# A two-layer gated cross-attention kernel: value copies ahead of five exponentials, and layer 1's queries projected as tokens, copied by ScalarE and turned around the third pair's keys

## The chip, the cores and the metric

The kernel is one program that runs on all 8 cores of one Trainium2 chip. The cores do not talk to each other: each has 128 of the 1024 query rows and all keys and values of its batch. A time is the device time in microseconds (us) of the slowest core of one execution, and lower is better.

## The reference, cut to what matters

Two decoder layers, each a gated cross-attention and a gated feed-forward block. The change touches layer 1's attention only:

```
q = _split_heads(queries @ Wq.T, N_HEAD, D_KEY)        # 16 heads of 64
k = _split_heads(keys @ Wk.T, N_HEAD, D_KEY)
v = _split_heads(values @ Wv.T, N_HEAD, D_VALUE)
scores = jnp.einsum('bhqd,bhkd->bhqk', q, k) * D_MODEL ** (-0.5) + attn_bias
weights = jax.nn.softmax(scores, axis=-1)
out = jnp.einsum('bhqk,bhkd->bhqd', weights, v)
...
x = x + jnp.tanh(g_xattn[1]) * _L1_xattn_ref(_layernorm(x, axis=-1), ctx_1024, ctx_1024, fside, ...)
```

`queries` is the layernorm of x (128 rows of 256 on a core), and `keys` and `values` are the context (1024 rows of 256). What is computed stays the same: queries of 16 heads of 64 columns, keys and values of the same heads, softmax over 1024 keys.

## The kernel before, in words

Each engine has its own instruction list, written out by hand; engines meet only at semaphores. TensorE (PE) projects, scores, turns and weighs; VectorE (DVE) adds the bias and takes row maxima (`maxima`, line 1154 before); ScalarE (ACT) takes the exponentials (line 918) and most copies out of PSUM; GpSimd (POOL) splits weights into high and low parts and scales the feed-forward weights.

Layer 1 works in eight pairs of heads. For a pair TensorE projects the keys in two halves of 512 columns (line 540), and ScalarE takes the high part (`high_keys1`, line 1000) and VectorE the low part (line 1249). The scores of a pair are twelve matmuls (`scores1`, line 618) into the PSUM tensor `ps_s`, whose two halves hold head 0 and head 1 of the pair. Step t of the loop over the 16 heads (`attention1`) turns the probabilities of head t by eight transposes (`turn_probs`, line 557), and between them stand the work of pair t/2+1 and the values and keys of later pairs, as the tables `FILL`, `MIDST` and `LATE` say. `bank_of` names the PSUM bank in which a unit of values ("V", quad, part) or keys ("K", pair, half) lands. Units in `IN_PS_S` (values of steps 3, 5, 7, 9, 10 and 13) use the first bank of `ps_s`, which is also the scores' own, so the next `scores1` waits with `free("s")` until ScalarE has copied those values (line 1025). The last quad of values counts also for `weigh_values` of head pair 6 (line 669), which waits for all of `v1out`.

Before the loop come the "early" units: keys of pairs 0, 1 and 2 (`early_keys`), values (`early_values`), and the query projection (line 835). `meanwhile1` stands between the scores of pair 0 and of pair 1. `scores1(1)` waits for both maxima of pair 0, since it overwrites their scores in `ps_s`; `scores1(0)` waits for the low parts of the keys and of the queries (`low_queries1`, line 1343, which waits for `high_queries1`, line 1045).

`largest(m, half)` (line 1259) is a reduction over half of a feed-forward matrix for its quantization scale; it does not depend on the attention.

Of the kernel before, what the change touches and what calls it, by code (L numbers as in the profile page):

```python
# [6 lines left out]
ACT = mybir.ActivationFunctionType  # L7
# [10 lines left out]
P = 128  # L18
# [3 lines left out]
DC = D // P  # L22
# [54 lines left out]
IN_PS_S = {unit for t in (3, 5, 7, 9, 10, 13) for unit in FILL[t] if unit[0] == "V"}  # L77
# [21 lines left out]
MIDST = [[unit for unit in units if unit[0] == "V"] for units in FILL]  # L99
# [17 lines left out]
def build(nc, x, ctxT, mask, fside, rows, cols, wq0, wk0, wv0, wo0, w_tern, wq1, wk1, wv1, wp1, w_ff, ident, out):  # L117
    loads = dict(x=x, ctxT=ctxT, mask=mask, fside=fside, cols=cols, wq0=wq0, wk0=wk0, wv0=wv0, wo0=wo0,
                 w_tern=w_tern, wq1=wq1, wk1=wk1, wv1=wv1, wp1=wp1, ident=ident)
    with ExitStack() as st:  # L120
        T = {}

        def sb(name, shape, dt=F32, stack=st):
            T[name] = stack.enter_context(nc.sbuf_tensor("t_" + name, shape, dt))
            return T[name]
# [6 lines left out]
        xnT = sb("xnT", [P, DC, P])  # L132
# [3 lines left out]
        for tile, parts in (("rows", ROWS), ("cols", COLS)):  # L136
            at = 0
# [62 lines left out]
        with ExitStack() as here:  # L200
            wq1_sb = sb("wq1", [P, DC, HEADS * DIM1], stack=here)
# [19 lines left out]
        with ExitStack() as here:  # L221
# [5 lines left out]
            v1 = sb("v1", [P, 2, KC, 4 * DIM1], stack=here)  # L227
# [16 lines left out]
        ps_t = st.enter_context(nc.psum_tensor("ps_t", [P, 2, 512], F32))  # L244
        ps_o = st.enter_context(nc.psum_tensor("ps_o", [P, 512], F32))
        ps_j = st.enter_context(nc.psum_tensor("ps_j", [P, 512], F32))

        def sem(name):
            return st.enter_context(nc.semaphore(name))

        G = {n: sem("s_" + n) for n in (
            "warm", "clock", "wk0part", "wv0hi", "wv0lo", "maskbias", "zeroed", "identbf", "tanh", "var", "sd", "xn", "xnT", "dve",
            "k0", "k0hi", "k0lo", "q0", "q0hi", "q0lo", "v0act", "v0dve",
            "y0", "res0", "turn_rec", "xint", "turn_int", "xintT", "ff0", "turn_x",
            "k1", "k1hi", "k1lo", "parthi", "parthi1", "ctxlo", "part", "q1", "q1hi", "q1lo", "j", "v1out",
            "wblkmax", "gmax", "wscale", "wover", "wsquare", "wgrid", "wfp4",
            "y1", "wturned", "centred", "xq", "turn_xq", "xqT", "gu", "silu", "hid", "hscale", "clamped", "square", "hq0", "hq1", "turn_h", "hT0", "hT1", "down",
            "final", "out")}
# [63 lines left out]
        def q1_four(q, n):  # L322

            return q[:, 4 * n:4 * n + 4, :].rearrange("p n q -> p (n q)")
# [16 lines left out]
        def early_bank(p, half):  # L341

            return ps_s[:, p, half * 512:(half + 1) * 512] if p < 2 else (ps_j, ps_o)[half][:, :]
# [158 lines left out]
        def _(pe):  # L502
# [60 lines left out]
            former = {}  # L563

            def free(name):

                if name in former:
                    pe.wait_ge(*former[name])
# [219 lines left out]
            def early_keys(p, halves=range(2), parts=range(2)):  # L788
                for half in halves:
                    if len(parts) == 2:  # L790
                        mm = project_keys1(p, half, early_bank(p, half))
                    else:
                        at, = parts
                        mm = project_keys1(p, half, early_bank(p, half), slice(256 * at, 256 * at + 256))
                    if parts[-1] == 1:
                        mm.then_inc(G["k1"], 1)
# [21 lines left out]
            for c in range(DC):  # L818
                mm = pe.matmul(ps_t[:, 1, 0:D], x_intT[:, c, :], tern[:, c, :], start=(c == 0), stop=(c == DC - 1))
# [9 lines left out]
            pe.wait_ge(G["xnT"], 2)  # L829

            for n in range(2):
                for i in range(4):
                    for c in range(DC):
                        at = (4 * n + i) * P
                        mm = pe.matmul(ps_t[:, n, i * P:(i + 1) * P], wq1_sb[:, c, at:at + P], xnT[:, c, :],  # L835
                                       start=(c == 0), stop=(c == DC - 1))
                mm.then_inc(G["q1"], 1)

            def meanwhile1():
                free("o")  # L840
                early_keys(2, (1,))
                former["o"] = G["k1lo"], 6
                early_values(2, (0, 1))

            def turned_weights(i, bank):
# [32 lines left out]
            for n in range(2):  # L878
                for j in range(2):
                    for at in range(GU_AT[n], GU_AT[n + 1], 512):  # L880
                        cols = slice(at, min(at + 512, GU_AT[n + 1]))
                        bank = gu_bank(n, j)[:, cols.start - GU_AT[n]:cols.stop - GU_AT[n]]
                        for c in range(DC):
                            mm = pe.matmul(bank, xqT[:, c, :], guT[:, j, c, cols], start=(c == 0), stop=(c == DC - 1))
# [10 lines left out]
            for half in range(2):  # L895
# [5 lines left out]
                for c in range(cols.start // P, cols.stop // P):  # L901
                    mm = pe.matmul(ps_o[:, 0:D], hT[:, c, :], dnT[:, c, :], start=(c == 0), stop=(c == FF // P - 1))
# [4 lines left out]
        def _(act):  # L907
# [94 lines left out]
            def take_early(p, halves=range(2)):  # L1002
                for half in halves:
                    act.wait_ge(G["k1"], 2 * p + half + 1)
                    high_keys1(p, half, early_bank(p, half))
            taken = [SK // (2 * P)]

            def take(unit):

                kind, n, part = unit  # L1010
                bank = banks[bank_of(L1, unit)]
                taken[0] += 1
                act.wait_ge(G["j"], taken[0])
                if kind == "K":
                    high_keys1(n, part, bank)
                elif kind == "W":
                    if n < 4:
                        dst = guT[:, n // 2, n % 2, :]
                    else:
                        dst = dnT[:, 4 * (n - 4):4 * (n - 4) + 4, :].rearrange("p c n -> p (c n)")  # L1020
                    act.activation(dst, bank.bitcast(BF16), ACT.Copy).then_inc(G["wturned"], 1)
                else:
                    if n >= 2:
                        act.wait_ge(S["l1"]["pv"], 2 * (n - 2) + 2)
                    act.activation(v1[:, n % 2, 2 * part:2 * part + 2, :].rearrange("p c n -> p (c n)"),  # L1025
                                   bank, ACT.Copy).then_inc(G["v1out"], 1)
# [13 lines left out]
            act.wait_ge(G["turn_x"], 2)  # L1040
            act.activation(xnT[:, :, :].rearrange("p c q -> p (c q)"), ps_t[:, 1, 0:D], ACT.Copy
                           ).then_inc(G["xnT"], 1)
            def high_queries1(n):
                act.wait_ge(G["q1"], n + 1)
                act.activation(q1_four(q1_hi, n), ps_t[:, n, :], ACT.Copy, scale=D ** -0.5).then_inc(G["q1hi"], 1)

            def square_weights(i):
                m, j = divmod(i, MCOLS // SUB)
                act.wait_ge(G["wover"], i + 1)
                if i >= 2:  # L1050
                    act.wait_ge(G["wgrid"], i - 1)
                act.activation(w_square[:, i % 2, :], w_raw[:, m, j * SUB:(j + 1) * SUB], ACT.Square,  # L1052
                               scale=SQUARE ** 0.5).then_inc(G["wsquare"], 1)
            take_early(1)
            high_queries1(0)
            take_early(2, (0,))
            high_queries1(1)
            exponentials(L1, 0)
            take_early(2, (1,))
            exponentials(L1, 1)  # L1060
            take(("V", 0, 2))
            for t in range(HEADS):
                for unit in LATE[t - 1] if t else []:
                    take(unit)
                copy_turned(L1, t)
                for i in QUANT[t - 2] if t >= 2 else []:
                    square_weights(i)
                if t + 2 < HEADS:
                    exponentials(L1, t + 2)
                for unit in MIDST[t]:  # L1070
                    take(unit)

            load_table(ACT.Sqrt)
            deviation()
# [24 lines left out]
        def _(dve):  # L1099
# [152 lines left out]
            def low_early(p, halves=range(2)):  # L1252
                for half in halves:
                    low_keys1(p, half, early_bank(p, half))

            def largest(m, half):

                dve.wait_ge(LD[("gate", "up", "down")[m]], 16)
                dve.tensor_reduce(wblk[:, 0, m, half * NBLK // 2:(half + 1) * NBLK // 2],
                                  blocks(w_raw[:, m, half * MCOLS // 2:(half + 1) * MCOLS // 2]), AX.X, ALU.max,  # L1260
                                  apply_absolute_value=True).then_inc(G["wblkmax"], 1)
                if (m, half) == (NMAT - 1, 1):
                    dve.wait_ge(G["wblkmax"], 2 * NMAT)
                    dve.tensor_reduce(wmax_p[:, :], wblk[:, 0, :, :], AX.X, ALU.max).then_inc(G["wblkmax"], 1)
# [76 lines left out]
            def low_queries1(n):  # L1341
                dve.wait_ge(G["q1hi"], n + 1)
                dve.scalar_tensor_tensor(out=q1_four(q1_lo, n), in0=ps_t[:, n, :], scalar=D ** -0.5,
                                         in1=q1_four(q1_hi, n).bitcast(F32), op0=ALU.mult, op1=ALU.subtract
                                         ).then_inc(G["q1lo"], 1)
# [88 lines left out]
                    if kind == "K":  # L1434
                        low_keys1(p, half, banks[bank_of(L1, (kind, p, half))])
            low_early(1)
            largest(1, 1)
            low_queries1(0)
            low_early(2, (0,))
            low_queries1(1)  # L1440
            dve.wait_ge(LD["fside"], 16)
            attention1()
# [174 lines left out]
```

## Time and profile before

| | |
|---|---|
| median of 3 runs | 189.78 us (189.75 to 189.8) |
| the profiled execution's own time | 189.72 us |
| its span, slowest core (core 6) | 187.9 us (all cores 186.1 to 187.9) |
| busy, share of that span | PE 94%, PE weight loads 78%, DVE 75%, ACT 63%, POOL 31% |
| granted TensorE clock, mean of a core | 0.998 to 1.000 of full speed |

All 8 cores have one program. Times below count from the span's start on core 6. Matmuls overlap, so the starts of neighbouring instructions say more than their durations. "The span" leaves out 1.8 us that the execution's own time includes.

### The profile page before, as it was taken

How to read it: one execution, taken by the hardware profiler on the slowest of the kernel's cores; microseconds unless marked ns; L12 is line 12 of the kernel's file. 1: busy time of each engine (PE TensorE's matmuls, PEld its weight loads, DVE VectorE, ACT ScalarE, POOL GpSimd, SP SyncE). 2: the span in 40 equal slices, each digit the busy share in tenths (PEclk: the TensorE clock that was granted, in tenths of full speed). 3: DMA queues.
4: the chain of work that ended last, by engine and by line, in shares of the span. 5: the costliest groups of instructions: out<-in, count | busy, mean ns of one | idle time of the engine just before them, and what ended most of it. 6: DMA issues, size and time to landing. Idle time of an engine off the chain costs nothing.

```text
span 187.9 us, 4482 instructions; the slowest of 8 cores (186.1 to 187.9 us)
## 1 busy us (share of the span) xinstructions
PE 176.5 (94%) x1786; PEld 147.5 (78%) x1786; DVE 140.6 (75%) x321; ACT 118.2 (63%) x208; POOL 57.7 (31%) x68
## 2 busy tenths in 40 slices
PE   7989999999989999999999999999999998988793
PEld 7657789777767789888897888978889897785682
DVE  2336798988897897883849888575848997595992
ACT  4254589998965146379456586575855786486430
POOL 8029200008435910000002635528133383300000
PEclk9999999999999999999999999999999999999999
DMA  2953869999369500000000000000004100000000
GB/s 60 196 210 79 201 178 232 235 330 303 131 195 246 232 3 0 0 3 0 2 0 3 0 0 5 0 0 3 2 0 157 70 2 3 0 3 0 0 3 28
DMA packets 4452, 14.65 MB, mean 78 GB/s; under 512 B 848, under 2 KB 1360, under 8 KB 3536
## 3 DMA queue, kind: packets, MB, share of 16 engines
q1 hardware_dynamic: 4288, 14.30, 26.7%
q8 instruction: 14, 0.23, 0.5%
q10 hardware_dynamic: 144, 0.07, 0.1%
q14 instruction: 6, 0.05, 0.1%
HBM read 11.09 MB, written 0.13 MB: 60 GB/s over the span
## 4 chain that ended last, share of the span: by engine, by line
PE 65%; DVE 20%; issue 5%; DMA 5%; ACT 3%; SPq 1%; DVEq 0%; ACTq 0%
PE ps_t L557 10%; PE ps_o L669 9%; PE ps_j L540 7%; PE ps_s L618 6%; DMA t_ctxT<-ctxT_dram 5%; DVE t_probs L1154 3%; PE ps_s L600 3%; PE ps_s L551 3%; PE ps_t L551 3%; PE ps_s L540 3%; PE ps_s L725 2%; PE ps_t L835 2%; PE ps_o L540 2%; PE ps_o L529 2%; PE ps_j L529 2%
## 5 line engine op out<-in xcount | busy, mean ns | idle before, releaser
L918 ACT ACTIVATE t_probs<-t_probs,t_negmax 128x1024 f32<-128x1024 f32 x32 | 36.8, 1150 | 17.9 <-DVE t_negmax L1154 17.8
L930 ACT ACTIVATE t_pt<-ps_t 128x512 f32<-128x512 f32 x49 | 27.4, 599 | 5.2 <-PE ps_t L557 5.0
L557 PE MATMUL ps_t<-t_ident,t_probs 128*128 128x128 f32 x224 | 30.0, 274 | 0.4 <-DVE t_pt L1174 0.4
L557 PEld LDWEIGHTS ps_t<-t_ident,t_probs 128*128 128x128 f32 x224 | 25.6, 140 | 4.6 <-issue 1.0
L456 POOL TENSOR_SCALAR t_rec_wide<-t_rec 128x128 f32<-128x128 f32 x12 | 4.7, 388 | 58.6 <-DVE t_rec L1161 26.6
L669 PE MATMUL ps_o<-t_pt,t_v 128*64 128x128 f32 (+1 forms) x416 | 21.5, 277 | 1.0 <-ACT t_v L1025 0.6
L1154 DVE CUSTOM_DVE_ANT_0 t_probs<-ps_s,t_mask_bias 128x1024 f32<-128x1024 f32 x16 | 19.4, 1219 | 3.3 <-PE ps_s L600 3.2
L669 PEld LDWEIGHTS ps_o<-t_pt,t_v 128*64 128x64 f32 (+1 forms) x416 | 16.7, 124 | 5.6 <-issue 4.2
L1154 DVE CUSTOM_DVE_ANT_0 t_probs<-ps_s,t_fside 128x1024 f32<-128x1024 f32 x16 | 19.4, 1216 | 2.0 <-PE ps_s L618 2.0
L483 POOL TENSOR_TENSOR t_w_fp<-t_w_fp,t_wblk 128x512 bf16<-128x512 bf16 x12 | 12.7, 1059 | 25.6 <-DVE t_w_fp L1396 25.6
L750 PE MATMUL ps_t<-t_clock 128*128 128x128 bf16 x218 | 14.9, 236 | 2.8 <-POOL t_clock L407 1.0
L750 PEld LDWEIGHTS ps_t<-t_clock 128*128 128x128 bf16 x218 | 14.1, 107 | 3.3 <-POOL t_clock L407 1.0
L1249 DVE TENSOR_TENSOR t_k_lo<-ps_j,t_k_hi 128x512 fp32r<-128x512 f32 x10 | 6.8, 684 | 11.2 <-ACT t_k_hi L1000 11.2
L479 POOL TENSOR_TENSOR t_w_raw<-t_w_raw,t_wblk 128x512 f32<-128x512 f32 x12 | 14.1, 1176 | 2.7 <-DVE t_wblk L1374 2.7
L600 PE MATMUL ps_s<-t_k,t_q 96*128 96x512 f32 x32 | 10.8, 424 | 0.0
L1399 DVE SCALAR_TENSOR_TENSOR t_w_raw<-t_w_square,t_w_raw 128x512 f32<-128x512 bf16 x12 | 9.4, 787 | 1.8 <-ACT t_w_square L1052 1.8
L618 PE MATMUL ps_s<-t_k_hi,t_q_hi 64*128 64x512 f32 x32 | 7.3, 440 | 1.4 <-issue 1.3
L1403 DVE SCALAR_TENSOR_TENSOR t_w_fp<-t_w_square,t_w_raw 128x512 bf16<-128x512 bf16 x12 | 8.3, 692 | 0.4
L1000 ACT ACTIVATE t_k_hi<-ps_j 128x512 fp32r<-128x512 f32 x10 | 5.9, 594 | 4.2 <-PE ps_j L540 4.2
L1052 ACT ACTIVATE t_w_square<-t_w_raw 128x512 bf16<-128x512 f32 x12 | 7.6, 637 | 1.3 <-POOL t_w_raw L479 1.3
L540 PE MATMUL ps_j<-t_ctx_hi,t_wk_hi 128*128 128x512 f32 (+1 forms) x22 | 8.4, 382 | 0.0
L540 PE MATMUL ps_j<-t_ctx_lo,t_wk_hi 128*128 128x512 f32 (+1 forms) x22 | 8.2, 375 | 0.0
(270 smaller groups left out, 435.5 us busy)
## 6 DMA issues: line engine op xcount, KB each, us to landing
t_w_raw<-w_ff_dram SPq DMA_DIRECT2D x3, 1024.0 KB, 12.3
t_k<-t_k_hi SPq DMA_DIRECT2D x16, 128.0 KB, 3.5
t_ctxT<-ctxT_dram SPq DMA_DIRECT2D x2, 512.0 KB, 9.0
t_k<-t_k_lo SPq DMA_DIRECT2D x8, 128.0 KB, 3.9
t_wk<-wk_dram SPq DMA_DIRECT2D x1, 1024.0 KB, 8.6
t_wq<-wq_dram SPq DMA_DIRECT2D x1, 1024.0 KB, 8.4
t_wv<-wv_dram SPq DMA_DIRECT2D x1, 1024.0 KB, 12.2
t_wp<-wp_dram SPq DMA_DIRECT2D x1, 1024.0 KB, 5.6
```

What stands on the lines that cost most here:

```text
L479: pool.tensor_tensor(w, w, spread(sub_blocks(3, i), SUB), ALU.mult).then_inc(G["wover"], 1)
L483: pool.tensor_tensor(blocks(sub(w_fp4, i)), blocks(sub(w_fp4, i)), spread(sub_blocks(2, i), SUB), ALU.mult).then_inc(G["wfp4"], 1)
L540: mm = pe.matmul(bank[:, cols], w, k, start=(n == 0), stop=(n == len(terms) - 1))
L551: mm = pe.matmul(bank[:, i * D:(i + 1) * D], k, w, start=(n == 0), stop=(n == len(terms) - 1))
L557: mm = pe.transpose(bank[:, i * P:(i + 1) * P], piece, eye)
L600: mm = pe.matmul(ps_s[:, t % 2, cols], q0[0:STACKED, h, p, :], k0[0:STACKED, p, cols], start=True, stop=True)
L618: mm = pe.matmul(ps_s[:, h, cols], q[rows, p, :], k[rows, slot, cols], start=(i == 0), stop=(i == len(terms) - 1))
L669: mm = pe.matmul(weighed[j * w:(j + 1) * w, :], values, pt[:, g % 2, j, c, :], start=(c == 0), stop=(c == KC - 1), skip_group_check=True)
L750: pe.matmul(bank, clock[:, :], clock[:, :], start=True, stop=True)
L918: act.activation(probs[:, t % NB, :], probs[:, t % NB, :], ACT.Exp, scale=-1.0, bias=negmax[:, n, t:t + 1], accum_out=den[:, n, t:t + 1]). ...
L930: act.activation(pt[:, g % 2, t % L.side, chunks, :].rearrange("p c q -> p (c q)"), turn_bank(L, t, half)[0], ACT.Copy).then_inc(s["copyac ...
L1154: dve.tensor_tensor_reduce(out=probs[:, t % NB, :], in0=ps_s[:, t % 2, :], in1=mask_bias[:, :] if L is L0 else fside_sb[:, :], scale=-1.0, ...
```

## The change

There are four edits.

1. `wq1` is projected with the tokens as the stationary operand: four matmuls of 512 columns instead of sixteen of 128. The result has tokens in partitions, so ScalarE copies it to SBUF (`take_tokens1`, into a part of `v1` that is still unused) and TensorE turns it back by eight 128x128 transposes, four on each side of the second half of pair 2's keys.
2. Those keys (`early_keys(2, (1,))`) move from behind the scores of pair 0 to ahead of them. ScalarE's copy of them moves ahead of the second `high_queries1` and of the first exponential.
3. In the loop ScalarE copies a value unit that lies in `ps_s` ahead of the exponential of head t+2, not behind it. This is so in the five steps 3, 5, 7, 9 and 13; in step 10 the values stand in `LATE`.
4. `largest(1, 1)` on VectorE moves from ahead of `low_queries1(0)` to behind `low_early(2, (0,))`.

```
+        q1_tokens = v1[:, 1, 0:4, :].rearrange("p c n -> p (c n)")
...
             for n in range(2):
-                for i in range(4):
-                    for c in range(DC):
-                        at = (4 * n + i) * P
-                        mm = pe.matmul(ps_t[:, n, i * P:(i + 1) * P], wq1_sb[:, c, at:at + P], xnT[:, c, :],
-                                       start=(c == 0), stop=(c == DC - 1))
-                mm.then_inc(G["q1"], 1)
+                for c in range(DC):
+                    mm = pe.matmul(ps_t[:, n, :], xnT[:, c, :], wq1_sb[:, c, n * 512:(n + 1) * 512],
+                                   start=(c == 0), stop=(c == DC - 1))
+                mm.then_inc(G["q1made"], 1)
+
+            def turn_queries1(n):
+                pe.wait_ge(G["q1tokens"], n + 1)
+                turn(ps_t[:, n, :], columns(q1_tokens[:, n * 512:(n + 1) * 512]), T["ident"][:, :]
+                     ).then_inc(G["q1"], 1)
+            turn_queries1(0)
+            free("o")
+            early_keys(2, (1,))
+            former["o"] = G["k1lo"], 6
+            turn_queries1(1)
 
             def meanwhile1():
-                free("o")
-                early_keys(2, (1,))
-                former["o"] = G["k1lo"], 6
                 early_values(2, (0, 1))
...
+            def take_tokens1(n):
+                act.wait_ge(G["q1made"], n + 1)
+                act.activation(q1_tokens[:, n * 512:(n + 1) * 512], ps_t[:, n, :], ACT.Copy
+                               ).then_inc(G["q1tokens"], 1)
...
             take_early(1)
+            take_tokens1(0)
+            take_tokens1(1)
             high_queries1(0)
             take_early(2, (0,))
+            take_early(2, (1,))
             high_queries1(1)
             exponentials(L1, 0)
-            take_early(2, (1,))
             exponentials(L1, 1)
...
+                for unit in MIDST[t]:
+                    if unit in IN_PS_S:
+                        take(unit)
                 if t + 2 < HEADS:
                     exponentials(L1, t + 2)
                 for unit in MIDST[t]:
-                    take(unit)
+                    if unit not in IN_PS_S:
+                        take(unit)
...
             low_early(1)
-            largest(1, 1)
             low_queries1(0)
             low_early(2, (0,))
+            largest(1, 1)
             low_queries1(1)
```

TensorE's list between the last early keys in `ps_j` and the values ahead of `scores1(1)`, before. Line 835 is the projection, 618 the scores of pair 0, 540 the second half of pair 2's keys:

```order
L835 MATMUL ps_t<-t_xnT,t_wq 128x128 x16
L618 MATMUL ps_s<-t_k_hi,t_q_hi 128x512 x2
L618 MATMUL ps_s<-t_k_lo,t_q_hi 128x512 x2
...
L540 MATMUL ps_o<-t_ctx_hi,t_wk_hi 128x512
L540 MATMUL ps_o<-t_ctx_lo,t_wk_hi 128x512
...
L551 MATMUL ps_j<-t_wv_hi,t_ctx_hi 128x256
```

And now, with the turning of the tokens (line 559, `t_v` is the part of `v1` that holds them), the keys at line 542 and the scores at 620:

```order
L835 MATMUL ps_t<-t_wq,t_xnT 128x512 x4
L559 MATMUL ps_t<-t_ident,t_v 128x128 x4
L542 MATMUL ps_o<-t_ctx_hi,t_wk_hi 128x512
L542 MATMUL ps_o<-t_ctx_lo,t_wk_hi 128x512
...
L559 MATMUL ps_t<-t_ident,t_v 128x128 x4
L620 MATMUL ps_s<-t_k_hi,t_q_hi 128x512 x2
L620 MATMUL ps_s<-t_k_lo,t_q_hi 128x512 x2
...
L553 MATMUL ps_j<-t_wv_hi,t_ctx_hi 128x256
```

The keys stood between the scores of pair 0 and the values; now only the values stand there.

VectorE's list ahead of the first maximum of layer 1 (line 1154, printed as ISA), before:

```order
L1249 TENSOR_TENSOR t_k_lo<-ps_s,t_k_hi 128x512 x2
L1259 TENSOR_REDUCE t_wblk<-t_w_raw 128x64
L1343 SCALAR_TENSOR_TENSOR t_q_lo<-ps_t,t_q_hi 128x512
L1249 TENSOR_TENSOR t_k_lo<-ps_j,t_k_hi 128x512
L1343 SCALAR_TENSOR_TENSOR t_q_lo<-ps_t,t_q_hi 128x512
L1154 ISA t_probs,t_negmax<-ps_s,t_fside 128x1024
```

And now:

```order
L1267 TENSOR_TENSOR t_k_lo<-ps_s,t_k_hi 128x512 x2
L1361 SCALAR_TENSOR_TENSOR t_q_lo<-ps_t,t_q_hi 128x512
L1267 TENSOR_TENSOR t_k_lo<-ps_j,t_k_hi 128x512
L1277 TENSOR_REDUCE t_wblk<-t_w_raw 128x64
L1361 SCALAR_TENSOR_TENSOR t_q_lo<-ps_t,t_q_hi 128x512
L1172 ISA t_probs,t_negmax<-ps_s,t_fside 128x1024
```

The reduction now stands between the two low parts of the queries, as the last but one piece ahead of the first maximum.

ScalarE's list in steps 3 and 4 of the loop, before. Line 918 is the exponential, 930 the copy of turned probabilities, 1025 values, 1000 keys, 1052 a square for the feed-forward weights:

```order
L930 ACTIVATE t_pt<-ps_t 128x512 x2
L918 ACTIVATE t_probs,t_den<-t_probs,t_negmax 128x1024
L1025 ACTIVATE t_v<-ps_s 128x512
L1000 ACTIVATE t_k_hi<-ps_j 128x512
L930 ACTIVATE t_pt<-ps_t 128x512 x2
L1052 ACTIVATE t_w_square<-t_w_raw 128x512
```

And now:

```order
L937 ACTIVATE t_pt<-ps_t 128x512 x2
L1032 ACTIVATE t_v<-ps_s 128x512
L925 ACTIVATE t_probs,t_den<-t_probs,t_negmax 128x1024
L1007 ACTIVATE t_k_hi<-ps_j 128x512
L937 ACTIVATE t_pt<-ps_t 128x512 x2
L1064 ACTIVATE t_w_square<-t_w_raw 128x512
```

The copy of the values out of `ps_s` and the exponential have changed places; nothing else moved in the loop.

## Rows read from the trace of the kernel before

**Rows 1.** The page: granted clock in 40 slices, and the chain's shares by engine.

```profile
PEclk9999999999999999999999999999999999999999
PE 65%; DVE 20%; issue 5%; DMA 5%; ACT 3%; SPq 1%; DVEq 0%; ACTq 0%
```

**Rows 2.** The chain that ended last: start us, us, what.

```profile
99.90 0.87 PE ps_t L557 x8
...
112.38 0.31 issue
...
144.41 1.21 DVE t_probs L1154
...
155.44 0.49 ACT t_v L1025
```

**Rows 3.** TensorE's timeline in the loop: start us, us, what, idle before and releaser.

```profile
88.58 1.04 PE L557 MATMUL ps_t<-t_ident,t_probs 128*128 128x128 f32 x8
89.55 0.50 PE L618 MATMUL ps_s<-t_k_hi,t_q_hi 64*128 64x512 f32 x2
...
98.23 0.28 PE L551 MATMUL ps_s<-t_wv_hi,t_ctx_lo 128*128 128x256 f32 x1
...
99.74 1.03 PE L557 MATMUL ps_t<-t_ident,t_probs 128*128 128x128 f32 x8
101.15 0.50 PE L618 MATMUL ps_s<-t_k_hi,t_q_hi 64*128 64x512 f32 x2 [0.38 <-issue]
...
156.07 1.97 PE L669 MATMUL ps_o<-t_pt,t_v 128*64 128x128 f32 x32 [0.64 <-ACT t_v L1025]
```

**Rows 4.** ScalarE's timeline in steps 3 and 13, same columns.

```profile
99.33 1.15 ACT L918 ACTIVATE t_probs<-t_probs,t_negmax 128x1024 f32<-128x1024 f32 x1 [1.51 <-DVE t_negmax L1154]
...
100.48 0.58 ACT L1025 ACTIVATE t_v<-ps_s 128x512 f32<-128x512 f32 x1
...
154.20 1.15 ACT L918 ACTIVATE t_probs<-t_probs,t_negmax 128x1024 f32<-128x1024 f32 x1 [0.91 <-DVE t_negmax L1154]
...
155.35 0.58 ACT L1025 ACTIVATE t_v<-ps_s 128x512 f32<-128x512 f32 x1
```

**Rows 5.** TensorE's timeline ahead of the loop.

```profile
73.71 3.81 PE L835 MATMUL ps_t<-t_xnT,t_wq 128*128 128x128 f32 x32
77.45 0.50 PE L618 MATMUL ps_s<-t_k_hi,t_q_hi 64*128 64x512 f32 x2
...
79.04 0.50 PE L540 MATMUL ps_o<-t_ctx_hi,t_wk_hi 128*128 128x512 f32 x1
...
80.53 0.28 PE L551 MATMUL ps_j<-t_wv_hi,t_ctx_hi 128*128 128x256 f32 x1
...
82.06 0.50 PE L618 MATMUL ps_s<-t_k_hi,t_q_hi 64*128 64x512 f32 x2
```

**Rows 6.** TensorE's timeline in layer 0: f32 matmuls of 512 columns.

```profile
11.39 3.67 PE L725 MATMUL ps_s<-t_ctxT,t_wk 128*128 128x512 f32 x8 [0.66 <-DMA t_ctxT<-ctxT_dram]
14.99 1.96 PE L742 MATMUL ps_t<-t_xnT,t_wq 128*32 128x128 f32 x64
```

**Rows 7.** ScalarE's timeline ahead of the loop.

```profile
75.77 0.60 ACT L1045 ACTIVATE t_q_hi<-ps_t 128x512 fp32r<-128x512 f32 x1 [1.23 <-PE ps_t L835]
76.26 0.59 ACT L1000 ACTIVATE t_k_hi<-ps_j 128x512 fp32r<-128x512 f32 x1
```

**Rows 8.** VectorE's timeline ahead of the loop.

```profile
75.29 1.21 DVE L1259 TENSOR_REDUCE t_wblk<-t_w_raw 128x64 f32<-128x1024 f32 x1
76.42 0.68 DVE L1343 SCALAR_TENSOR_TENSOR t_q_lo<-ps_t,t_q_hi 128x512 fp32r<-128x512 f32 x1
77.02 0.68 DVE L1249 TENSOR_TENSOR t_k_lo<-ps_j,t_k_hi 128x512 fp32r<-128x512 f32 x1
...
79.25 1.23 DVE L1154 CUSTOM_DVE_ANT_0 t_probs<-ps_s,t_fside 128x1024 f32<-128x1024 f32 x1 [0.38 <-PE ps_s L618]
...
80.40 1.22 DVE L1154 CUSTOM_DVE_ANT_0 t_probs<-ps_s,t_fside 128x1024 f32<-128x1024 f32 x1
```

More of the change, by code:

```diff
@@ L254, in build @@
             "y0", "res0", "turn_rec", "xint", "turn_int", "xintT", "ff0", "turn_x",
-            "k1", "k1hi", "k1lo", "parthi", "parthi1", "ctxlo", "part", "q1", "q1hi", "q1lo", "j", "v1out",
+            "k1", "k1hi", "k1lo", "parthi", "parthi1", "ctxlo", "part", "q1made", "q1tokens", "q1", "q1hi", "q1lo", "j", "v1out",
             "wblkmax", "gmax", "wscale", "wover", "wsquare", "wgrid", "wfp4",
```

## The prediction

> **What bounds the kernel now.** I read the page first, then the chain that ended last, then the timelines of TensorE, ScalarE and VectorE around the places of the change. The chain spends 65% of the span on TensorE and 20% on VectorE, and the granted clock is full in every slice [rows 1]. So a microsecond of TensorE's list in layer 1's attention is mostly a microsecond of the kernel, whether it is work or waiting. Two places of the chain in the loop are no work. The first is a wait ahead of the scores in steps 4, 6, 8 and 10: 0.38 us once, and 0.31 us three times, of which one row stands there [rows 2, 3]. The second is the values' copy of 0.49 us in the chain ahead of the weighing at 156.07, where TensorE sat idle for 0.64 us with ScalarE's `t_v` as the releaser [rows 2, 3].
>
> What ends the first kind of wait is not named by the page ("issue"), but the times name it. ScalarE's copy of the values out of `ps_s` runs from 100.48 for 0.58 us, to 101.06, and the scores start at 101.15 [rows 3, 4]. That copy stood in the queue behind an exponential which itself waited 1.51 us for VectorE and ran from 99.33 [rows 4]. The values were finished long before: their last matmul starts at 98.23 and takes 0.28 us, so 98.51 [rows 3].
>
> **Edit 3, the copies ahead of the exponentials.** In step 3 ScalarE was idle from about 97.8 to 99.33 (the 1.51 us in the bracket), and the values are there at 98.51. Copied first, they are out at 98.51 + 0.04 + 0.58 = 99.1, before the exponential can start at 99.33. The exponential is not delayed, and the scores no longer wait for the copy. What waits next? Scores of pair 3 also need the maximum of head 5, which was there when ScalarE's exponential of it started at 99.33; they come 1.4 us later. So the wait goes altogether. Its size has two readings. As idle time it is 0.38 us. From start to start, turning to scores takes 1.41 us here (99.74 to 101.15) and 0.97 us where nothing is waited for (88.58 to 89.55) [rows 3], so 0.44 us. The three other steps give 0.31 us as idle time [rows 2], and about 0.06 more by the second reading. In step 13 the exponential of head 15 waited 0.91 us for VectorE until 154.20 and the copy came at 155.35 [rows 4]. Copied ahead, the last values are out before 154.2, so the weighing loses its whole wait, 0.64 us [rows 3]. Behind it come turns of head 15, whose exponential ends at 154.20 + 1.15 = 155.35, some 2 us before TensorE reaches them, so nothing takes the place of this wait. Sum of the edit: 0.38 + 3 x 0.31 + 0.64 = 1.95 us at least, 1.95 + 4 x 0.06 = 2.2 us at most. I take 2.15.
>
> Is the gain kept? Between these steps TensorE's own list is the chain. Only from about 141 to 154 does the chain run over VectorE (one row stands for it [rows 2]); that stretch begins with keys which TensorE makes, so it moves with TensorE, and it ends in the exponential and the copy that edit 3 takes off the path. I count the gain in full.
>
> **Edits 1, 2 and 4, ahead of the loop.** These must be walked through, since a wait appears.
>
> TensorE's work: the projection took 77.45 - 73.71 = 3.74 us in 32 records [rows 5]. It now has 8 records of 512 columns. Such f32 records stand in layer 0: 8 of them from 11.39 to the next group's start at 14.99, 3.60 us [rows 6]. That saves 0.14 us. (The stretch there may hold a wait, so up to 0.3 us could be saved, and at worst nothing.) Eight transposes are added. Eight of probabilities take 0.87 us [rows 2], so four take 0.44. Net work: 0.87 - 0.14 = +0.73 us.
>
> The rule of the Trainium skill for the same thing, in "FP8 and Floating Point Precision", TensorE Precision Notes (full f32 goes four times through the array), with "TensorE: Matmul & The Clock Gate", Back-to-back issue gap (columns over 2.4 GHz plus 2.5 ns), gives 4 matmuls x 4 passes x 0.216 = 3.45 us as an estimate. By it the net work would be +0.58 us, and the sum hardly other, since the wait below is set by VectorE as well.
>
> The walk, from the same start at 73.71. TensorE has issued the projection at 77.31, and its last result is there at 73.71 + 3.67 = 77.38 [rows 6]. ScalarE copies the second tokens at 77.4, 0.60 us as its other 512-column copies, with the next one 0.49 later [rows 7], so `high_queries1(0)` starts at 77.9; the first turning (77.31 to 77.75) is done by then. It ends at 78.5. VectorE follows 0.05 later, as it did from 75.77 + 0.60 to 76.42 [rows 7, 8]. Its list is now: low queries (0.60 to the next start), low keys (0.60), the reduction (1.13, 75.29 to 76.42), low queries (0.60), and then the maximum of head 0 [rows 8]. That is 78.55 + 0.60 + 0.60 + 1.13 + 0.60 = 81.48. In between, the second high queries are ready in time: TensorE turns them at 79.24 to 79.68, ScalarE needs 0.60, so 80.4, against 80.88 when VectorE comes to them.
>
> TensorE meanwhile: keys 77.75 + 1.49 (79.04 to 80.53) = 79.24, turning 79.68, scores of pair 0 from 79.68. The maximum started 1.80 us after the scores' start before (77.45 to 79.25) [rows 5, 8], which gives 81.48 too. So the queue and the scores set the first maximum together. The second maximum starts 1.15 later at 82.63 and ends 1.22 later, at 83.85 [rows 8].
>
> Scores of pair 1 overwrite `ps_s` and wait for both maxima. Before, TensorE had keys (1.49) and values (1.53) to do between them, and came at 82.06, 0.4 us after the second maximum had ended (80.40 + 1.22 = 81.62) [rows 5, 8]. Now only the values stand there: 79.68 + 1.59 + 1.53 = 82.80, and it waits until 83.9. So a new wait of 1.1 us appears on the chain. Scores of pair 1 start at 83.9 in place of 82.06: +1.84 us, of which 0.73 is work and 1.1 the wait.
>
> Behind this point step 0 goes in its old order and with its old lists; the exponentials of heads 0 and 1 follow their maxima as before. VectorE, ScalarE and TensorE are all about 1.8 us late, and from there TensorE is the bound, so nothing takes it back. Edit 4 frees the reduction's old place, where VectorE now idles for the queries, and puts 1.13 us into the stretch ahead of the first maximum. It costs nothing extra only because the scores come no earlier than 81.48 anyway: the cover is TensorE's own delay. If the scores came earlier, it would be up to 1.1 us.
>
> **The sum.** +1.84 - 2.15 = -0.3 us. Against the profiled execution's own time, 189.72 us (span 187.9 and 1.8 around it), this gives 189.4 us. That execution lies 0.06 us under the median of the runs, 189.78.
>
> **The rivals.**
>
> First, the wait ahead of pair 1 doesn't appear, or is taken back in steps 0 to 2. This would be so if the maxima came some 1 us earlier than in my walk. Then only the work is left, +0.73 - 2.15 = -1.4 us, 188.3 us. Against it stands that the two maxima have 1.15 us from start to start and cannot start before the scores of pair 0 have ended. Chance 0.11.
>
> Second, slower: VectorE comes to the first maximum later than 81.48. Its chain is ScalarE's second token copy, the first high queries, and four pieces in a row, and it has no slack at all; every 0.1 us that any of them is late goes into the new wait. If ScalarE's second high queries come over 0.5 us later than 80.4, VectorE waits there as well. The kernel gets slower than before by over 0.2% once the front costs 2.15 + 0.38 = 2.5 us in place of 1.84, so from 0.7 us more. With 1.1 us more (one more piece of the reduction's size) it is 190.5 us. Chance 0.13.
>
> Third, the change in the loop doesn't do what it says: the waits ahead of the four scores only change their cause, for instance to the low parts of the keys or to the maxima, and only the 0.64 us of step 13 is won. Then +1.84 - 0.64 = +1.2 us, 190.9 us. Against it stands the exact meeting of copy end and scores start in all four steps, and that the maximum is there 1.4 us earlier. Chance 0.10.
>
> Fourth, the clock. Every slice of this trace is at full clock, the upper of the two levels, 2.4 GHz, and TensorE's longest gap at the end of the loop, 0.64 us, did not change it [rows 1, 3]. The new gap of 1.1 us stands behind four transposes, scores and values. If the clock fell to 1.2 GHz behind it, each us of matmuls would take two; for the 1.59 us of scores that is +1.6 us, for the 3 us up to the first turning's end and the next values it is +3, so 191 to 192.4 us. Chance 0.04, since transposes make up much of the loop at full clock.
>
> The Trainium skill, "TensorE: Matmul & The Clock Gate", Part 4: PE-mode transpose, says that transposes don't count as busy for the clock; this speaks for the fourth rival, and in the rows the clock stays full through steps that each have eight of them.
>
> **How the numbers follow.** My forecast has 0.60, the four rivals 0.11, 0.13, 0.10 and 0.04, and 0.02 is left for something slower that I don't see. 0.2% is 0.38 us, about what a measurement of this kernel can tell from no change. The forecast's own range is 188.9 to 189.9: front between +1.5 and +2.1, loop between -1.95 and -2.3. It lies across the line of 189.4, so its 0.60 splits into 0.33 faster, 0.26 within 0.2%, and 0.01 slower. With the first rival that makes faster 0.44. The second and third give 0.05 to within 0.2% in their milder forms and 0.18 to slower; with the fourth and the rest, same is 0.31 and slower 0.25. The range for 8 in 10 takes in the forecast, the mild half of the first rival and the second one: 188.6 to 190.5. It leaves out most of the third, the fourth and the hard half of the first.
>
> **What the new profile would show.** Right: on TensorE an idle stretch of about 1.1 us ahead of the scores of pair 1, released by `t_negmax` (line 1172); those scores 10.2 us after the projection's start, in place of 8.35 (82.06 - 73.71); turning to scores 0.97 us in steps 4, 6, 8 and 10; no idle time ahead of the weighing in step 14; exponentials still released by VectorE. The distance from scores of pair 1 to the last weighing would be 2.15 us shorter. Wrong: maxima that start before 81 or after 82 on this scale; a value copy that ends after VectorE's maximum is ready, so that the exponential slides; turns that wait for an exponential; a granted clock under full in steps 0 to 2; or a stretch from 141 to 154 in which VectorE's list, and not TensorE's, turns out to keep the old time.

## The result, and the profile after

| | before | after |
|---|---|---|
| median of 18 runs each, taken in turn | 189.62 us (189.15 to 191.01) | 189.22 us (188.66 to 189.65) |
| ratio of after to before | | 0.9971, 95% interval 0.9958 to 0.9984 |
| span of the profiled execution, slowest core | 187.9 us | 186.9 us (all cores 186.1 to 186.9) |

The change makes the kernel 0.29% faster, 0.55 us by the ratio (0.3 to 0.8). The page of the kernel after: the busy line, the granted clock in 40 slices, and the chain's shares by engine.

```profile
PE 175.7 (94%) x1770; PEld 144.7 (77%) x1770; DVE 141.3 (76%) x321; ACT 119.9 (64%) x210; POOL 58.0 (31%) x68
...
PEclk9999999999999999999999999999999999999999
...
PE 68%; DVE 18%; DMA 4%; issue 4%; ACT 4%; SPq 1%; DVEq 0%
```

The clock is full as in [rows 1], and the "issue" share has gone from 5% to 4%. Now the stretch ahead of the loop on TensorE, which answers to [rows 5] (start us, us, what, idle before and releaser; core 1):

```profile
73.10 3.67 PE L835 MATMUL ps_t<-t_wq,t_xnT 128*128 128x512 f32 x8
76.61 0.60 PE L559 MATMUL ps_t<-t_ident,t_v 128*128 128x128 f32 x4
76.96 0.48 PE L542 MATMUL ps_o<-t_ctx_hi,t_wk_hi 128*128 128x512 f32 x1
...
78.44 0.60 PE L559 MATMUL ps_t<-t_ident,t_v 128*128 128x128 f32 x4
78.97 0.50 PE L620 MATMUL ps_s<-t_k_hi,t_q_hi 64*128 64x512 f32 x2
...
80.56 0.39 PE L553 MATMUL ps_j<-t_wv_hi,t_ctx_hi 128*128 128x256 f32 x1
...
83.27 0.50 PE L620 MATMUL ps_s<-t_k_hi,t_q_hi 64*128 64x512 f32 x2 [1.03 <-DVE t_negmax L1172]
```

The projection takes 3.51 us now (73.10 to 76.61), turning comes on both sides of the keys, and the new wait is the bracket in the last row: 1.03 us, released by the second maximum. Scores of pair 1 start 83.27 - 73.10 = 10.17 us after the projection, in place of 8.35 [rows 5]. VectorE's list there, which answers to [rows 8]:

```profile
77.92 0.69 DVE L1361 SCALAR_TENSOR_TENSOR t_q_lo<-ps_t,t_q_hi 128x512 fp32r<-128x512 f32 x1 [3.16 <-ACT t_q_hi L1057]
78.53 0.68 DVE L1267 TENSOR_TENSOR t_k_lo<-ps_j,t_k_hi 128x512 fp32r<-128x512 f32 x1
79.13 1.21 DVE L1277 TENSOR_REDUCE t_wblk<-t_w_raw 128x64 f32<-128x1024 f32 x1
80.26 0.68 DVE L1361 SCALAR_TENSOR_TENSOR t_q_lo<-ps_t,t_q_hi 128x512 fp32r<-128x512 f32 x1
80.85 1.21 DVE L1172 CUSTOM_DVE_ANT_0 t_probs<-ps_s,t_fside 128x1024 f32<-128x1024 f32 x1
...
81.99 1.22 DVE L1172 CUSTOM_DVE_ANT_0 t_probs<-ps_s,t_fside 128x1024 f32<-128x1024 f32 x1
```

It idles 3.16 us for the queries and then runs without a gap through both maxima. In the loop, ScalarE's steps 3 and 13, which answer to [rows 4]:

```profile
99.77 0.60 ACT L1032 ACTIVATE t_v<-ps_s 128x512 f32<-128x512 f32 x1 [0.73 <-PE ps_s L553]
100.55 1.16 ACT L925 ACTIVATE t_probs<-t_probs,t_negmax 128x1024 f32<-128x1024 f32 x1 [0.18 <-DVE t_negmax L1172]
...
152.91 0.60 ACT L1032 ACTIVATE t_v<-ps_s 128x512 f32<-128x512 f32 x1
153.84 1.15 ACT L925 ACTIVATE t_probs<-t_probs,t_negmax 128x1024 f32<-128x1024 f32 x1 [0.33 <-DVE t_negmax L1172]
```

The copy stands first and the exponential still waits for VectorE behind it, 0.18 and 0.33 us, so it did not slide. TensorE beside it, which answers to [rows 3]:

```profile
100.96 1.03 PE L559 MATMUL ps_t<-t_ident,t_probs 128*128 128x128 f32 x8
101.92 0.50 PE L620 MATMUL ps_s<-t_k_hi,t_q_hi 64*128 64x512 f32 x2
...
153.59 1.46 PE L867 MATMUL ps_s<-t_wp,t_attn 128*128 128x256 f32 x6
154.98 1.20 PE L671 MATMUL ps_o<-t_pt,t_v 128*64 128x128 f32 x18
```

Turning to scores is 0.96 us, the distance without a wait, and the weighing of step 14 follows the output's matmuls directly. (The last row shows only the first 18 of its records.)

Cores reach the projection at different times in every execution: 71.9 to 73.7 us before, 72.4 to 73.1 after. From there on they agree within 0.06 us. So the distances from the projection's start tell more than spans, and the rest of this text uses them. In some executions cores of one die or of both had a lower granted clock, about 0.85, and took some 17 us longer; the ratios leave these out, and since the kernel called keys back had no other executions, it has no ratio and its row is core 4's, with the clock full.

The end of a distance is the start of VectorE's last instruction. It is this row before (core 6, projection at 73.71) and this one after (core 1, projection at 73.10):

```profile
185.31 0.48 DVE L1559 SCALAR_TENSOR_TENSOR t_x<-ps_o,t_scalars,t_x 128x256 f32<-128x256 f32 x1 [0.60 <-PE ps_o L902]
```

```profile
184.22 0.48 DVE L1577 SCALAR_TENSOR_TENSOR t_x<-ps_o,t_scalars,t_x 128x256 f32<-128x256 f32 x1 [0.60 <-PE ps_o L909]
```

Each row of this table is one core's TensorE timeline (the slowest core, if not said otherwise), with VectorE's last instruction at the end, read as start times less that of the projection:

```
kernel                     scores   scores   scores   weighing  last
                           pair 0   pair 1   pair 3   step 14   instruction
before                      3.74     8.35    27.44     82.36    111.60
after                       5.87    10.17    28.82     81.88    111.12
copies only                 3.74     8.34    26.99     80.04    109.30
queries only                5.86    10.19    29.28     84.20    113.45
reduction back              5.87    10.11    28.76     81.81    111.06
last copy only              3.73     8.34    27.44     81.60    110.85
copies and maximum          3.74     8.34    26.98     79.86    109.11
keys back (core 4)          5.67    10.24    28.88     81.93    111.18
keys ahead                  5.13     9.37    28.01     81.06    110.31
all copies ahead            3.74     8.35    27.18     80.51    109.76
```

After is 1.82 us late at the scores of pair 1 and 0.48 us early at the end: 2.30 us were won in the loop.

### The profile page after: what moved, and what is told of

Its sections match the earlier page's. It is cut to its first block, busy times and chain, and to the rows that moved or that the text cites. A ratio compares the mean times of both kernels' runs of the same rounds, so it can differ in the third digit from the quotient of the medians.

```text
span 186.9 us, 4452 instructions; the slowest of 8 cores (186.1 to 186.9 us)
## 1 busy us (share of the span) xinstructions
PE 175.7 (94%) x1770; PEld 144.7 (77%) x1770; DVE 141.3 (76%) x321; ACT 119.9 (64%) x210; POOL 58.0 (31%) x68
## 4 chain that ended last, share of the span: by engine, by line
PE 68%; DVE 18%; DMA 4%; issue 4%; ACT 4%; SPq 1%; DVEq 0%
PE ps_t L559 11%; PE ps_o L671 10%; PE ps_j L542 7%; PE ps_s L620 6%; DMA t_ctxT<-ctxT_dram 4%; PE ps_s L553 4%; DVE t_probs L1172 3%; PE ps_s L602 3%; PE ps_t L553 3%; PE ps_s L542 3%; PE ps_s L727 2%; PE ps_t L835 2%; PE ps_s L867 2%; PE ps_o L531 2%; PE ps_j L531 2%
## 5 line engine op out<-in xcount | busy, mean ns | idle before, releaser
L1417 DVE SCALAR_TENSOR_TENSOR t_w_raw<-t_w_square,t_w_raw 128x512 f32<-128x512 bf16 x12 | 9.9, 827 | 0.9 <-ACT t_w_square L1064 0.8
L920 ACT ACTIVATE t_ln<-t_mv,t_eps 128x1 f32<-128x1 f32 x4 | 1.2, 294 | 11.3 <-DVE t_mv L1141 11.3
```

## The experiments

**Copies only.** Edit 3 in the kernel before, nothing else:

```
+                for unit in MIDST[t]:
+                    if unit in IN_PS_S:
+                        take(unit)
                 if t + 2 < HEADS:
                     exponentials(L1, t + 2)
                 for unit in MIDST[t]:
-                    take(unit)
+                    if unit not in IN_PS_S:
+                        take(unit)
```

> Edit 3 alone: the five value copies stand ahead of the exponentials, the queries and the early keys are as in the kernel before. Theory A (the loop wins what the five waits cost, and all of it is kept): scores of pair 1 start 8.35 us after the projection's start as before, the way from there to the last weighing of step 14 is 2.3 us shorter, and the time is 2.3 us below before (ratio 0.988). Theory B (edit 3 wins little by itself and the kernel after owes its time to the front): within 0.5 us of before (ratio above 0.997).

Ratio 0.986 (0.984 to 0.9881), 186.69 us. By distance 2.30 us less. Theory A holds in the distances; the ratio gives 2.65 us, with an interval of 2.3 to 3.0. The 2.3 us of the expectation had been read from the changed kernel's trace, so its agreement shows that the gain stands by itself, and is no new test of its size. Theory B falls. This kernel beats both the one before and the one after.

**Queries only.** The changed kernel with the loop's old order, so edits 1, 2 and 4 alone:

```
-                for unit in MIDST[t]:
-                    if unit in IN_PS_S:
-                        take(unit)
                 if t + 2 < HEADS:
                     exponentials(L1, t + 2)
                 for unit in MIDST[t]:
-                    if unit not in IN_PS_S:
-                        take(unit)
+                    take(unit)
```

> Edits 1, 2 and 4 alone, the loop as before. Theory A (0.7 us of added work and a new wait of 1.1 us ahead of the scores of pair 1, both kept to the end): 1.8 us above before (ratio 1.0095), scores of pair 1 10.2 us after the projection's start. Theory B (the delay is taken back in the loop, where exponentials have slack): less than 0.5 us above before (ratio below 1.003).

Ratio 1.0087 (1.0067 to 1.0107), 191.04 us. By distance 1.85 us more, as much at the end as at the scores of pair 1 (1.84). So nothing of the front's cost is given back by the loop, and theory B falls. In its trace the old wait in step 4 is there again:

```profile
100.75 1.03 PE L559 MATMUL ps_t<-t_ident,t_probs 128*128 128x128 f32 x8
102.17 0.50 PE L620 MATMUL ps_s<-t_k_hi,t_q_hi 64*128 64x512 f32 x2 [0.38 <-issue]
```

The two halves add up: -2.30 + 1.85 = -0.45, against -0.48 for both together.

**Reduction back.** The changed kernel without edit 4:

```
             low_early(1)
+            largest(1, 1)
             low_queries1(0)
             low_early(2, (0,))
-            largest(1, 1)
             low_queries1(1)
```

> The changed kernel with the reduction of edit 4 in its old place, ahead of the low queries. Theory A (the scores of pair 0 and VectorE's list end together, so the reduction is covered): within 0.1 us of the changed kernel, the first maximum 7.65 to 7.75 us after the projection's start, VectorE idle 1.1 us more in front of it. Theory B (VectorE's list alone sets the first maximum): up to 1.1 us below the changed kernel, the wait ahead of the scores of pair 1 gone.

Ratio to before 0.995 (0.993 to 0.9971); the distance to the end is 0.06 us less than in the changed kernel. VectorE's and TensorE's rows (core 1, projection at 72.95):

```profile
79.61 0.69 DVE L1361 SCALAR_TENSOR_TENSOR t_q_lo<-ps_t,t_q_hi 128x512 fp32r<-128x512 f32 x1 [0.54 <-ACT t_q_hi L1057]
80.63 1.22 DVE L1172 CUSTOM_DVE_ANT_0 t_probs<-ps_s,t_fside 128x1024 f32<-128x1024 f32 x1 [0.33 <-PE ps_s L620]
```

```profile
83.06 0.50 PE L620 MATMUL ps_s<-t_k_hi,t_q_hi 64*128 64x512 f32 x2 [0.97 <-DVE t_negmax L1172]
```

With the reduction out of the way VectorE waits for the queries (0.54) and then for the scores (0.33). Together that is 0.87 us of idle time ahead of the maximum, where 1.1 was expected. The first maximum starts at 7.68 us in place of 7.75, and TensorE's wait is 0.97 in place of 1.03. So the reduction was covered but for 0.06 us, and the scores' own start holds the maximum. Theory A.

**Last copy only.** The kernel before with one of the five copies moved:

```
+                if t == 13:
+                    for unit in MIDST[t]:
+                        take(unit)
                 if t + 2 < HEADS:
                     exponentials(L1, t + 2)
-                for unit in MIDST[t]:
-                    take(unit)
+                if t != 13:
+                    for unit in MIDST[t]:
+                        take(unit)
```

> The kernel before with one of the five copies moved, that of step 13. Theory A (each wait is worth its own idle time, and this one 0.64 to 0.71 us): 0.7 us below before (ratio 0.9963), the weighing of step 14 starts without an idle time released by the values' copy. Theory B (VectorE's chain from 141 to 154 us holds the end): no change, and a wait on an exponential or on a maximum in its place.

Ratio 0.9962 (0.9944 to 0.9979). That is 0.72 us by the ratio; by distance it is 0.75 us at the end and 0.76 at the weighing. Theory A, though by distance a little above its 0.64 to 0.71. TensorE's rows (core 7):

```profile
153.46 1.46 PE L860 MATMUL ps_s<-t_wp,t_attn 128*128 128x256 f32 x6
154.85 1.97 PE L669 MATMUL ps_o<-t_pt,t_v 128*64 128x128 f32 x32
```

The bracket of [rows 3] is gone, and no other wait came in its place. The other four copies are then worth 2.30 - 0.75 = 1.55 us.

**Keys ahead.** The copies-only kernel and edit 2 alone, the queries projected as before:

```
+            free("o")
+            early_keys(2, (1,))
+            former["o"] = G["k1lo"], 6
+
             def meanwhile1():
-                free("o")
-                early_keys(2, (1,))
-                former["o"] = G["k1lo"], 6
                 early_values(2, (0, 1))
...
             high_queries1(1)
-            exponentials(L1, 0)
             take_early(2, (1,))
+            exponentials(L1, 0)
```

> The copies-only kernel with pair 2's keys ahead of the scores of pair 0 (edit 2 alone), no tokens, no added work. Theory A (the wait belongs to the order: keys, scores, then only values up to the second maximum): scores of pair 1 start 9.5 us after the projection's start instead of 8.35, after an idle stretch of 1.1 us, and the time is 1.1 us above the copies-only kernel. Theory B (the wait belongs to the turned queries): no wait and the time of the copies-only kernel.

Ratio 0.9946 (0.9919 to 0.9973) to before. By distance 1.01 us above copies only, with no work added. The wait is there without any turned query (core 0):

```profile
83.00 0.50 PE L618 MATMUL ps_s<-t_k_hi,t_q_hi 64*128 64x512 f32 x2 [0.97 <-DVE t_negmax L1159]
```

Theory A: the wait belongs to the order. The scores of pair 1 came at 9.37, not 9.5, since the keys took 1.39 us here (pair 0's scores moved from 3.74 to 5.13), and not the 1.49 that I had read from start to start.

**Keys back.** The turned queries and the copies of edit 3, with the keys and the reduction in their old places:

```
             turn_queries1(0)
-            free("o")
-            early_keys(2, (1,))
-            former["o"] = G["k1lo"], 6
             turn_queries1(1)
 
             def meanwhile1():
+                free("o")
+                early_keys(2, (1,))
+                former["o"] = G["k1lo"], 6
                 early_values(2, (0, 1))
...
             take_early(2, (0,))
-            take_early(2, (1,))
             high_queries1(1)
             exponentials(L1, 0)
+            take_early(2, (1,))
...
             low_early(1)
+            largest(1, 1)
             low_queries1(0)
             low_early(2, (0,))
-            largest(1, 1)
             low_queries1(1)
```

> Queries projected as tokens and turned (edit 1) and the copies of edit 3, but pair 2's keys and the reduction in their old places. Theory A (the turned queries come 1.8 us later whatever stands around them, and the delay only shows elsewhere): the scores of pair 0 wait 0.7 us for the queries' low part and start 5.5 to 5.6 us after the projection's start, those of pair 1 come at 10.1 to 10.2 us without a wait, and the time is that of the changed kernel within 0.1 us. Theory B (the wait is the fault of the keys' new place): about 1.0 us below the changed kernel.

TensorE's rows (core 4, projection at 71.70):

```profile
75.21 0.60 PE L559 MATMUL ps_t<-t_ident,t_v 128*128 128x128 f32 x4
76.06 0.66 PE L559 MATMUL ps_t<-t_ident,t_v 128*128 128x128 f32 x4 [0.25 <-ACT t_v L1052]
77.37 0.50 PE L620 MATMUL ps_s<-t_k_hi,t_q_hi 64*128 64x512 f32 x2 [0.65 <-DVE t_q_lo L1361]
```

TensorE now waits 0.25 us for the token copy and 0.65 for the low queries, and not for the maxima. Scores of pair 0 are earlier than in the changed kernel (5.67), those of pair 1 are not (10.24), and the end is 0.06 us behind the changed kernel's. Both starts lie beyond what was expected, by up to 0.07 us (5.5 to 5.6, and 10.1 to 10.2). Theory A on the times: with turned queries the keys' move trades one wait for another of the same size. It puts work under the queries' way through ScalarE and VectorE and takes it from under the maxima. Against copies only, edit 1 by itself then costs 111.18 - 109.30 = 1.88 us, and edits 2 and 4 together take back 0.06 of it.

**Copies and maximum.** The copies-only kernel, and in step 11 VectorE takes head 13's maximum ahead of the weighed values:

```
+                    if t == 11:
+                        maxima(L1, t + 2)
                     if t % L1.side and t > L1.side:
                         take_weighed(L1, t // L1.side - 1)
-                    if t + 2 < HEADS:
+                    if t + 2 < HEADS and t != 11:
                         maxima(L1, t + 2)
```

> The copies-only kernel, and in step 11 VectorE takes the maximum of head 13 ahead of the weighed values of pair 4 instead of behind them. The scores of step 12 there start just behind that maximum. Theory A (the last 0.17 us in the loop in which TensorE waits for VectorE goes; the weighing of step 12 has over 1.5 us to spare for the values that are now later): 0.1 to 0.2 us below the copies-only kernel, by distances from the projection's start. Theory B (the later weighed values hold the weighing of step 12, or the next maximum): same or slower than the copies-only kernel.

Ratio 0.9864 (0.9838 to 0.989), which does not tell it from copies only. By distance it is 0.19 us less, as theory A has it. TensorE in step 12 (core 0), where the kernel before needed 1.14 us from turning to scores:

```profile
142.07 1.03 PE L557 MATMUL ps_t<-t_ident,t_probs 128*128 128x128 f32 x8
143.03 0.50 PE L618 MATMUL ps_s<-t_k_hi,t_q_hi 64*128 64x512 f32 x2
```

That is 0.96, so the last wait of this kind is gone. Of what I ran this is the fastest by distance.

**All copies ahead.** Every value copy in `MIDST` ahead of its step's exponential, so those of steps 0, 2, 4, 6, 8, 11 and 12 too (step 10's stays in `LATE`):

```
                 for unit in MIDST[t]:
-                    if unit in IN_PS_S:
+                    if unit[0] == "V":
                         take(unit)
...
-                    if unit not in IN_PS_S:
+                    if unit[0] != "V":
```

> The copies-only kernel with every value copy of the loop ahead of its step's exponential, those in the other banks too. Theory A (a copy ahead pays only where it was what TensorE waited for; elsewhere the exponential slides by up to 1.6 us, which its slack of some 3 us covers): within 0.2 us of the copies-only kernel. Theory B (the earlier the copy the better): at least 0.3 us below the copies-only kernel. Theory C (sliding exponentials reach TensorE): over 0.3 us above it.

Ratio 0.9899 (0.9861 to 0.9937). By distance 0.46 us above copies only, so theory C, and my slack was too generous. ScalarE in steps 0 to 1 and in step 12 (core 0):

```profile
85.41 1.14 ACT L918 ACTIVATE t_probs<-t_probs,t_negmax 128x1024 f32<-128x1024 f32 x1
...
87.50 1.16 ACT L918 ACTIVATE t_probs<-t_probs,t_negmax 128x1024 f32<-128x1024 f32 x1
...
88.63 0.60 ACT L1000 ACTIVATE t_k_hi<-ps_o 128x512 fp32r<-128x512 f32 x1
...
148.31 0.60 ACT L1025 ACTIVATE t_v<-ps_j 128x512 f32<-128x512 f32 x1 [2.58 <-PE ps_j L551]
148.80 1.15 ACT L918 ACTIVATE t_probs<-t_probs,t_negmax 128x1024 f32<-128x1024 f32 x1
```

In step 12 ScalarE idles 2.58 us for values that are not projected yet. The maximum that this exponential needs is there from about 147.37 on (VectorE started it at 146.15 and took 1.22), so the exponential starts some 1.4 us late at 148.80. The copies of turned probabilities behind it are late as well, and between the scores of pair 7 and the weighing of step 14 TensorE falls back by 0.27 us. In step 0 the sliding exponentials push the high part of a key half to 88.63. VectorE's low part follows and frees the bank of the first weighing, 0.18 us late (the table shows it at pair 3 as 27.18 against 26.99). That these two releases are the cause I read from the order of starts; it wasn't tried by itself.

Values that are not ready do not always cost something. In step 8 ScalarE idles even longer, and the exponential starts 2.86 us after its maximum was there (VectorE started it at 123.63 and took 1.22):

```profile
127.22 0.60 ACT L1025 ACTIVATE t_v<-ps_t 128x512 f32<-128x512 f32 x1 [3.30 <-PE ps_t L551]
127.71 1.14 ACT L918 ACTIVATE t_probs<-t_probs,t_negmax 128x1024 f32<-128x1024 f32 x1
```

Yet from the scores of pair 3 to those of pair 7, across steps 4, 6, 8 and 11, nothing is lost against copies only: 70.59 - 27.18 = 43.41 us in place of 70.39 - 26.99 = 43.40. There the slack that I had assumed was real.

## Why the prediction was right, point by point

**The range, the sign and the size.** -0.3 us was forecast, the ratio gives -0.55 us (-0.3 to -0.8) and the distances give -0.48. The time of 189.22 us is in the range, but how close it comes to 189.4 says little, as the kernel before also had a median 0.16 us lower in these runs than in the three of its table. The measured gain is the larger one. The forecast, 0.16%, lay inside the 0.2% counted as no change; the ratio's 0.29% lies outside it, with an interval (0.16% to 0.42%) that reaches across the line.

**The new wait.** Its place, its releaser and its size were right: 1.1 us forecast, 1.03 found as idle time and 83.27 - 80.56 - 1.53 = 1.18 from starts, `t_negmax` at line 1172. Scores of pair 1 came 10.17 us after the projection, 10.2 forecast. The walk through VectorE's queue gave the first maximum at 81.48 - 73.71 = 7.77 us, and it started at 7.75. What the prediction gives as its reason, that only the values now stand between the scores, is one of two. Keys ahead shows that this order makes the wait without any turned query; keys back shows that with turned queries the old order brings the scores of pair 1 no earlier (10.24 against 10.17). So the 1.1 us are not a price of edit 2 that leaving it out would save; they belong to edit 1 as much.

**The added work** was put at +0.73 us. The projection takes 3.51 us, not 3.60; both groups of eight records are 3.67 us long, so the difference lies between the last record and the next instruction. Turning and keys took from 76.61 to 78.97, 2.36 us, against 2.37 forecast (77.31 to 79.68). So the scores of pair 0 start at 5.87 in place of 5.97. That did not move the sum, because the queue of VectorE ended at the same time. Whether the turning or the keys were mis-sized is open: with the 1.39 us that the keys took in keys ahead, in place of 1.49, the added work is 5.87 - 3.74 - 1.39 = 0.74 us, in which case two errors of 0.1 us cancelled.

The Trainium skill's rule for full f32, four passes ("FP8 and Floating Point Precision", TensorE Precision Notes) at columns over 2.4 GHz plus 2.5 ns each ("TensorE: Matmul & The Clock Gate", Back-to-back issue gap), gives 3.45 us as an estimate; the trace's 3.51 lies 0.06 from it, nearer than my row (0.09).

**The loop's gain** is the term that was mis-sized: 2.15 us taken, 2.30 found, and the upper bound of 2.2 was passed. The four waits were right by the second reading (0.44 + 3 x 0.37 = 1.55 forecast, 1.55 found). For step 13 I had taken the bracket, 0.64 us, where the kernel with that copy alone gives 0.75. Idle time in a bracket counts from a modelled end of the last matmul, and without a wait the weighing starts 0.07 us ahead of that end (153.46 + 1.46 = 154.92 against 154.85 in last copy only). That makes the wait 0.71; the other 0.04 us is not accounted for.

**The cover of the reduction** was right: putting it back gains 0.06 us, where it takes 1.13. The two bounds of the first maximum, the scores and VectorE's list, were 0.07 us apart.

**The rivals.** The first (no wait, or one that is taken back) is refuted by the bracket of 1.03 us and by queries only, where all of the delay is left at the end. The second (VectorE later than in the walk) is refuted by the first maximum's start at 7.75 us. The third (waits that only change their cause) by the 0.96 us in step 4, and by the 2.30 us of copies only. The fourth, the clock: the granted clock of the profiled execution is 0.999 to 1.000 on every core after, with a gap of 1.03 us behind transposes, scores and values. The Trainium skill, "TensorE: Matmul & The Clock Gate", Part 4: PE-mode transpose, says that transposes don't count as busy for the clock. Here, mixed with matmuls, they cost no clock; no run has a long stretch of transposes alone.

## What to carry to other kernels

In a queue that runs in order, put an operation that is ready early and is waited for ahead of one that itself still waits. The swap is free when the copy ends before the other's releaser does. Here five such swaps gave 2.30 us. The same swap on the other value copies gave nothing: steps 2 to 8 had the slack to bear it, and in all it cost 0.46. When work is moved out from between a result and the wait on it, price the order itself: moving pair 2's keys cost 1.01 us with no instruction added, though with the turned queries, which wait elsewhere, the same move cost nothing. And run the parts of a mixed change by themselves: this one's sum of -0.5 us hid a gain of 2.3 and a cost of 1.85.

## What the runs showed that I had not expected

A core's distance from the projection to VectorE's last instruction repeats within 0.06 us over the eight cores of an execution (before 111.57 to 111.63, after 111.12 to 111.15), while the projection's own start moves by up to 1.8 us between them. Nearly all of the spread between the cores comes from ahead of it. Stretches that no edit touched repeat between kernels too: to the scores of pair 1 it is 8.34 or 8.35 us in all five kernels that keep the old front. That is why differences of 0.06 to 0.19 us could be read from one trace here, where a ratio of an experiment has an interval of 0.3 to 0.7 us to each side. The 0.06 us are at the edge of this, since the cores of the kernel before differ by as much.
